# Chunked phase: conv0 and gate0 through the bank of the results, preparation pairs divided over slot borders

**Profile.** How to read it: one execution, slowest core, us unless ns; L and a number is a source line. 1 busy time by engine, 2 the same in 40 slices (tenths; PEclk the granted TensorE clock), 3 DMA queues, 4 the chain that set the end, 5 groups by cost and what they waited for, 6 DMA issues and landing times. The chain is left out here.

```text
span 25288.9 us, 434296 instructions
## 1 busy us (share of the span) xinstructions
PE 20695.5 (82%) x97134; PEld 7732.7 (31%) x97134; DVE 22687.6 (90%) x27363; ACT 15629.2 (62%) x24791; POOL 20517.5 (81%) x18978
## 2 busy tenths in 40 slices
PE   7887788888888888887888888888778888888887
PEld 4444444443222222222222222222342222222222
DVE  7777777778999999999999999999869999999999
ACT  4554454523666666666666666666666666666666
POOL 5555555524999999998999999999748888888888
PEclk9998888899999999998888888888889999999999
DMA  5565788742111111111111111111241111111111
GB/s 84 85 87 81 78 80 80 76 95 75 35 36 36 36 35 36 36 36 35 39 39 39 39 39 39 40 38 39 81 152 33 33 33 33 33 32 33 33 33 31
DMA packets 1444661, 1295.88 MB, mean 51 GB/s; under 512 B 638384, under 2 KB 1060528, under 8 KB 1443312
## 3 DMA queue, kind: packets, MB, share of 16 engines
q1 hardware_dynamic: 1436384, 1259.61, 25.9%
q0 software_dynamic: 7056, 25.69, 0.2%
HBM read 303.02 MB, written 206.05 MB: 20 GB/s over the span
## 5 line engine op out<-in xcount | busy, mean ns | idle before, releaser
L442 POOL TENSOR_TENSOR chunked_hc<-chunked_hs,chunked_cc 128x512 f32<-128x512 f32 x3136 | 3935.3, 1274 | 586.0 <-PE chunked_psY L812 302.6
L442 POOL TENSOR_TENSOR backward_hc<-backward_hs,backward_cc 128x512 f32<-128x512 f32 x3136 | 3943.4, 1275 | 279.0 <-DVE backward_hs L661 254.7
L442 POOL TENSOR_TENSOR forward_hc<-forward_hs,forward_cc 128x512 f32<-128x512 f32 x3136 | 3926.6, 1273 | 178.0 <-DVE forward_hs L664 150.8
L664 DVE TENSOR_TENSOR_SCAN chunked_hs<-chunked_da,chunked_hs,chunked_psX 128x512 f32<-128x512 f32 x3136 | 3975.5, 1270 | 0.0
L661 DVE TENSOR_TENSOR_SCAN backward_hs<-backward_da,backward_hs,backward_psX 128x512 f32<-128x512 f32 x3136 | 3974.4, 1270 | 0.0
L664 DVE TENSOR_TENSOR_SCAN forward_hs<-forward_da,forward_hs,forward_psX 128x512 f32<-128x512 f32 x3136 | 3972.4, 1269 | 1.3
L561 ACT ACTIVATE backward_da<-backward_psD,backward_decay 128x512 f32<-128x512 f32 x3136 | 2079.2, 684 | 1142.0 <-PE backward_psD L791 1049.8
L561 ACT ACTIVATE forward_da<-forward_psD,forward_decay 128x512 f32<-128x512 f32 x3136 | 2078.3, 684 | 968.6 <-PE forward_psD L791 901.1
L649 DVE TENSOR_TENSOR chunked_psX<-chunked_bb,chunked_psX 128x512 f32<-128x512 f32 x3136 | 2120.4, 679 | 601.6 <-PE chunked_psX L799 576.5
L561 ACT ACTIVATE chunked_da<-chunked_psD,chunked_decay 128x512 f32<-128x512 f32 x3136 | 2068.0, 683 | 892.0 <-PE chunked_psD L791 740.2
L649 DVE TENSOR_TENSOR backward_psX<-backward_bb,backward_psX 128x512 f32<-128x512 f32 x3136 | 2111.4, 676 | 186.5 <-PE backward_psX L799 169.9
(11 more groups left out here) (344 smaller groups left out, 44664.3 us busy)
## 6 DMA issues: line engine op xcount, KB each, us to landing
ah_st<-ah_parts SPq DMA_DIRECT2D x1344, 112.0 KB, 4.7
av_st<-av_parts SPq DMA_DIRECT2D x1344, 112.0 KB, 4.7
forward_stack<-forward_parts SPq DMA_DIRECT2D x2352, 64.0 KB, 2.0
backward_stack<-backward_parts SPq DMA_DIRECT2D x2352, 64.0 KB, 2.0
chunked_stack<-chunked_parts SPq DMA_DIRECT2D x2352, 64.0 KB, 2.0
le_hin<-h_att SPq DMA_DIRECT2D x28, 1120.0 KB, 5.8
le_vin<-v_att SPq DMA_DIRECT2D x28, 1120.0 KB, 5.7
forward_xin<-x SPq DMA_DIRECT2D x98, 257.0 KB, 2.8
```

What stands on the lines that cost most here:

```text
L442: eng.tensor_tensor(hc[:, u % SUMS, :], hs[:, u, :], cc[p][:, :], ALU.mult).then_inc(c_done, 1)
L664: eng.tensor_tensor_scan(hs[:, u, :], da[:, u % DECAYS, :], source[:, :], hs[:, u, T - 1:T], ALU.mult, ALU.add).then_inc(scan_done, 1)
```

**Timings so far.**

- median of 3 runs: 25265.36 us
- the profiled execution's own time: 25290.78 us
- its span: 25288.9 us
- chunked phase, first to last product of VectorE (start times): 18876.2 to 25274.5 us
- busy in 21000 to 24000 us: VectorE: 2734.59 us
- GpSimd: 2673.35 us
- TensorE (matmuls): 2424.45 us
- ScalarE: 1988.11 us
- granted clock there: 0.95

**Reference program.**

```python
xz = jnp.einsum('gld,ed->gle', x, in_proj_w)
xi, z = jnp.split(xz, 2, axis=-1)
xc = conv_general_dilated(xi, conv_w, padding=[(3, 0)], ...)      # 4 taps
u = silu(xc + conv_b)
dt, Bm, Cm = split(einsum(u, x_proj_w), [2, 18])
delta = softplus(einsum(dt, dt_proj_w) + dt_proj_b)
...
h = h * exp(delta * A) + (delta * u) * Bm      # over the tokens
y = (h . Cm) + u * D
y = y * silu(z)
out = chunks + einsum(y, out_proj_w)
```

**Patch.** A copy of the phase's function, `chunked_phase`, serves the chunked kind. In it conv0 and gate0 are written to psR, whose users (center, conv0, out, gate0) take turns that are counted; conv1, gate1, step0, step1, B and C stay in psD. Conv0's four taps are divided over the slots 6 and 7. Of conv1, step0, step1, B and C the first half of the matmuls is issued at the end of the slot before, the second half after the next replication of the inputs. No slot is held. The gates move from slot 16 to 17 and 18, the output projection from 13 to 11, and the addition of the result from 15 to 13.

```diff
-        held=(7, 8), conv0=7, conv1=9, step0=12, gate0=16, gate1=16, step1=20, bsel0=24, csel0=28,
+        conv0=6, conv1=9, step0=12, gate0=17, gate1=18, step1=20, bsel0=24, csel0=28,
...
-        ygate0=22, ygate1=6, out=13, result=15, twice=(1, 3, 4, 5, 17, 19, 21, 23, 25, 27, 29, 31)),
+        ygate0=22, ygate1=6, out=11, result=13, twice=(1, 3, 4, 5, 17, 19, 21, 23, 25, 27, 29, 31)),
...
+    users = {"out": 2 * UNITS + plan["out"], "conv0": plan["conv0"], "gate0": plan["gate0"]}
+    if layer3:
+        users["center"] = plan["center"]
+    starts = sorted((UNITS * (m - 1) + at_slot, name, m) for name, at_slot in users.items() for m in range(CHUNKS))
+    turns = {(name, m): k for k, (_, name, m) in enumerate(starts)}
...
+                if b == 0:
+                    eng.activation(xc[p][:, 0, :], psR[:, :], ACT.Silu,
+                                   bias=W["convb"][:, 0:1]).then_inc(r_drained, 1)
...
+            def conv(m, p, b, half):
+                if half == 0:
...
+                    if b == 0:
+                        need(eng, r_drained, turn("conv0", m))
+                    else:
+                        wait_bank(eng, "conv1", m)
+                out = psD[bank("conv1", m, p)] if b else psR
+                for k in range(TAPS // 2 * half, TAPS // 2 * (half + 1)):
+                    mm = eng.matmul(out[:, :], wconv[:, k, b, :], source(p, TAPS - 1 - k), start=(k == 0),
+                                    stop=(k == TAPS - 1), skip_group_check=True)
+                if half == 1:
+                    mm.then_inc(filled if b else r_filled, 1)
...
+            def half_of(name, weights, m, p, half):
+                if half == 0:
+                    wait_bank(eng, name, m)
...
+                mm = eng.matmul(psD[bank(name, m, p)][:, :], weights[half], xc[p][:, half, :],
+                                start=(half == 0), stop=(half == 1), skip_group_check=True)
...
+                late.append((plan[name] - 1, lambda m, p, step=step: step(m, p, 0)))
+                steps.append((plan[name], lambda m, p, step=step: step(m, p, 1)))
+            for half in (0, 1):
+                steps.append((plan["conv0"] + half, lambda m, p, half=half: conv(m, p, 0, half)))
...
                     for v in replicas(u):
                         m, unit = chunk_of(c, v)
                         if v < UNITS or not last:
                             replicate(m, p if v < UNITS else 1 - p, unit)
+                    if not last:
+                        for step in due(late, u):
+                            step(c + 1, 1 - p)
                     if u == plan["out"] and not first:
                         project_out(c - 1, 1 - p)
```

602 lines of the change are left out of this document (601 added, 1 removed).

**Estimate beforehand.** The prediction took each chunk to be bound by the loop from step0 through ScalarE, GpSimd and the stack. Terms of -2.4, +1.93 and about +0.2 us gave -0.3 us a chunk, about -30 us over 98: 25235 us, range 25080 to 25345.

**Outcome.** New time over old: 1.0152, so slower.

The changed kernel took 25640.53 us (25626.61 to 25652.84), the kernel before 25259.95 us beside it: 1.0152 times as long (95% interval 1.0134 to 1.0169), 381 us slower. Over 98 chunks that is 3.9 us each. The predicted range ended at 25345 us.

The account below looks back on a forecast made before the run.

Parts of the forecast that it names:

- a loop: In each chunk, step0's result passes ScalarE and GpSimd to the transferred stack, for which TensorE waits 1.8 us.
- step0 would end hardly earlier: At step0: 2.4 us less TensorE idle time, but 1.93 us of projection between its halves and 0.2 us of new waits.
- TensorE's stalls around convolution would mostly go: Ahead of step0, conv0 and gate0 in psR, no held slots and halved pairs remove an estimated 2.4 us of idle time.
- the rest of the loop stays as it is: From GpSimd's start to the stack's arrival, 30.75 us of GpSimd's own work and the transfer, none of it shortened.
- the predicted sum: Per chunk, -2.4 + 1.93 and about +0.2 us, giving -0.3 us, times 98 about -30 us.
- the order's other waits: Waits that the new order makes in each chunk, estimated at about +0.2 us.
- The strongest way to the slower side: Step0's first half waits for one more exponential, so step0 ends 0.5 us later in each chunk: about 25315 us.
- a gain at convolution comes back as a wait for the stack: At the stack's transfer: what VectorE gains beyond the 0.3 us a chunk returns as a longer wait.

**Why the prediction was wrong.**

The main cause of the measured outcome is the gates' slot. The change moves the gates from slot 16 to 17 and 18, two slots ahead of step1, and ScalarE then does a table load, two silus and a table load (22056.92 to 22060.61, 3.7 us) just where TensorE needs psD's bank and the next exponential for step1. In the chunk followed in the trace TensorE idles 2.79 and 1.61 us, its clock falls to half, step1's first half takes 2.07 us, and VectorE waits 3.64 us for the psX matmul of unit 20 behind it, 3.03 us in the mean of the chunks. The clock is the smaller part of this: step1's halves took 3.2 us together in the mean, and 2.15 us in the kernel before, so 1.1 us of the 3.6 us that VectorE waited at units 20 and 21, an estimate from these rows. Put back to slot 16 in the changed kernel, the gates gave back 275 of the 381 us (25365.41 us); moved to 18 in the kernel before, with nothing else changed, they cost 306 us (25563.94 us).

The prediction cut the chunk into a loop: step0, through ScalarE and GpSimd to the stack, and back to the next step0. Divided up from the traces (80 chunks; means of the stretches from the product of unit 0 to step0's softplus, from there to GpSimd's first step of it, from there to the end of its last part for the stack, and from there to the next chunk's product; the last row has the psX matmul repeated in three more slots, which kept the clock up):

```
                                      to softplus  to GpSimd  GpSimd's part  to next chunk   sum
before                                      26.11       3.70          21.69          13.90  65.40
after                                       26.08       3.71          24.50          15.01  69.30
after, gates at 16                          25.36       3.70          21.67          15.82  66.55
before, gates at 18                         26.37       3.70          24.64          13.72  68.43
after, gates at 16, clock kept up           25.98       3.70          21.77          14.17  65.62
```

The stretches add up to the period by construction: they show where the time went, not that this loop sets the period.

- That step0 would end hardly earlier, since the projection of 1.9 us was put between its halves: right in the sum, by luck in its terms. The stretch to the softplus was 26.11 us and became 26.08; 0.3 us less was predicted. But from the chunk's first product to the end of step0's matmuls TensorE's idle time fell by 1.2 us (4.06 to 2.87), where 2.4 were counted, and its busy time grew by 1.1 us (22.01 to 23.09), where the projection was counted with 1.93: both terms were about twice too large. The projection shows as VectorE's wait of 1.82 us at unit 12.
- That TensorE's stalls around convolution would mostly go: right in kind, and too hopeful in size. VectorE's waits at units 8 to 14 fell by 1.5 us, to 3.05, and TensorE's idle time by the 1.2 us just named.
- That the rest of the loop stays as it is ("the change shortens none of it", 30.75 us): this step failed. It was true that nothing shortens it, and the prediction took that for a fixed stretch. GpSimd's part grew by 2.8 us: its last split now waits 2.7 us in each chunk for ScalarE, which itself waited 2.71 us for step1's pair, late behind the block of the gates. And the end of the chunk grew by 1.1 us, where B's pair often runs at the lower clock: its first half took over 1.6 us in 48 of 80 chunks, with 2.08 us of VectorE's waits at units 24 and 25, against 0.68 us in the others. The move of the gates, plain in the diff, has no term of its own in the predicted sum; the order's other waits were put at 0.2 us.
- The strongest way to the slower side that was named, step0 late by one exponential and 25315 us, was not the one that came. The mechanism was akin, a first half waiting for an exponential, at step1; but with step1 undivided the kernel still took 25599.93 us, so the block on ScalarE made the wait, and the division mainly chose the unit.
- That a gain at convolution comes back as a wait for the stack: not shown. With the gates at 16 and the psX matmul repeated, the time was 1.0007 times that of before (0.9997 to 1.0016), and TensorE did wait for the stack again, 1.2 us in nearly every chunk. But VectorE's product of unit 0, which is next in line, waited 0.47 us, as it did (0.46 us) with the gates at 16 alone, where TensorE hardly waited for the stack. What took up the gain were waits elsewhere: 1.82 us at unit 12 and 1.13 us at units 24 and 25, against under 0.1 and 0.38 us in the kernel before.

The other 106 us, 1.1 us a chunk, remain with the gates put back. Units 24 and 25 then wait 2.5 us, 2.1 us more than before, and units 8 to 14 1.7 us less. Keeping the clock up there brought the kernel from 1.0042 to 1.0007 times the time before; B's pair undivided brought it to 1.0023 and made a new wait at unit 17. How much the division itself costs there stays open. So does the projection's new place: every changed kernel waits 1.82 us at unit 12 behind it, and no run put it back.

In ScalarE's block the engine's order counts: in the kernel after, gate0's result was there at 22053.51 (start 22052.49 and 1.02 us), and its silu ran at 22058.21, behind the first split of step0's sizes (22056.27 to 22056.90), which waited 1.21 us for GpSimd, and a table load. The Trainium skill, "PSUM — Partial Sum Buffer", section "Engine vs sequencer instructions", says that ScalarE's queue is strictly first in, first out; the trace agrees.

**What to carry to other kernels.**

A step that is moved by two slots in a schedule of in-order engines takes its whole block with it, here two table loads and two silus; look up what stands two slots behind on each engine that waits for that block, before counting what the rest of the change gains. Of a stretch that a prediction takes as fixed, ask whether the change can lengthen it, not only whether it shortens it. A wait that shows on one engine need not cost the engine that sets the pace: see whether that one waits behind it. And a stall that lets TensorE's clock fall, as it did here, is paid twice: once as the wait, and again in the next large matmul pair.

**What the runs showed of the hardware.**

In the kernel before with its gates moved to slot 18, step1's pair ran at half the clock (0.50 granted) behind two waits of TensorE, of 1.98 and 1.23 us, and took 3.78 us, where the same shapes took 1.98 us at step0 at 1.00. These 1.80 us are more than half of the 3.08 us that VectorE waited there. With the gates back at slot 16 in the changed kernel, three more repeated psX matmuls per chunk, at slots 18, 20 and 22, brought the granted clock of the stretch from 0.91 back to 0.95, and the kernel from 1.0042 to 1.0007 times the time before.

A table load kept ScalarE for 1.28 us and no longer: in the changed kernel the activation ahead of it ended at 22056.90, the load began at 22056.92, and the silu began at 22058.21. The Trainium skill, "ScalarE: Activation LUTs", section "What ACT_TABLE_LOAD costs", has about 1283 ns for the load, with which the trace agrees, and a drain of about 1380 ns besides, for which there is no room between these rows; here the measurement decides.
